# Removing TensorE's product on zeros from the units of a recurrence

### What does this kernel compute?

```python
def step(h, x_t):
    hid = jnp.broadcast_to(h[:, None, :], (Bn, Sn, Hn))
    combined = jnp.concatenate([hid, enc_hiddens], axis=2)
    score = jnp.tanh(jnp.einsum('bsk,kh->bsh', combined, W_att))
    score = jnp.einsum('bsh,h->bs', score, V_att[:, 0])
    attn = jax.nn.softmax(score, axis=-1)
    context = jnp.einsum('bs,bsh->bh', attn, enc_hiddens)
    inp = jnp.concatenate([x_t, context], axis=1)
    gz, gr, gh = jnp.split(inp @ Wi + b, 3, axis=1)
    rz, rr, rh = jnp.split(h @ Uh, 3, axis=1)
    z = jax.nn.sigmoid(gz + rz)
    r = jax.nn.sigmoid(gr + rr)
    hh = jnp.tanh(gh + r * rh)
    h_new = z * h + (1.0 - z) * hh
    return (h_new, h_new)
...
x = x + _L0_xcond_ref(_layernorm(x, axis=-1), ctx_1024, cond_1024, ...)
```

### What does the change do?

The product on zeros is no longer issued, and its buffer with the memset that filled it is gone. Units 64 to 99 keep their modulation product.

```diff
@@ -207,7 +207,6 @@
     with ExitStack() as ctx:
-        zeros = sbuf(ctx, nc, "zeros", [P, T], BF16)
         gx = sbuf(ctx, nc, "gx", [P, T, 3, B])
@@ -244,7 +243,6 @@
             @block.vector
             def _(e):
-                e.memset(zeros[:], 0.0).then_inc(s.halved, 1)
                 e.tensor_scalar(uh_h[:], uh[:, H * P:(H + 1) * P], 0.5, None, ALU.mult).then_inc(s.halved, 1)
@@ -331,8 +329,6 @@
                         e.matmul(k.ps[:, 6, 12 * l + 2 * at:12 * l + 2 * at + 2], mods[l][:, at * P:(at + 1) * P], k.condT,
                                  start=(n == MOD_UNIT), stop=True, skip_group_check=True).then_inc(s.modded, 1)
-                    else:
-                        e.matmul(sco[1 - b], zeros[:, 0:P], zeros[:], start=True, stop=True)
```

### Where does the old version spend its time?

The page is one execution under the profiler, slowest core; times in us unless marked ns, Lnnn a source line. Parts: engine busy times, 40 slices in busy tenths (PEclk is TensorE's granted clock), DMA queues, the critical chain, the costliest instruction groups (busy, mean ns, idle before and its releaser), DMA issues. The chain is left out here.

```text
span 4388.6 us, 84136 instructions
## 1 busy us (share of the span) xinstructions
PE 3820.0 (87%) x24206; PEld 2612.1 (60%) x24561; DVE 3167.8 (72%) x18983; ACT 2382.0 (54%) x8507; POOL 431.9 (10%) x342
## 2 busy tenths in 40 slices
PE   8999999999999998978888888888885347979888
PEld 7999999999999997723333333333333224634457
DVE  7999999999999998566666666666673555556543
ACT  5666666666666665436555555655553222246332
POOL 4000000000000000011111111111110010034310
PEclk9999999999999999979888888998887568989998
DMA  1000000000000000121222221211220004400001
GB/s 61 2 2 2 2 2 2 2 2 2 2 2 2 2 2 2 37 65 28 52 57 52 57 52 39 57 40 39 47 50 22 4 0 113 115 27 5 14 6 44
DMA packets 92097, 122.03 MB, mean 28 GB/s; under 512 B 28291, under 2 KB 75582, under 8 KB 91395
## 3 DMA queue, kind: packets, MB, share of 16 engines
q1 hardware_dynamic: 91651, 116.82, 10.5%
HBM read 85.42 MB, written 30.53 MB: 26 GB/s over the span
## 5 line engine op out<-in xcount | busy, mean ns | idle before, releaser
L1343 DVE TENSOR_REDUCE I-42397nmax<-ps 128x1 f32<-128x512 f32 x768 | 500.8, 686 | 200.9 <-PE ps L1011 191.0
L1231 ACT ACTIVATE I-42400prob<-ps 128x512 f32<-128x512 f32 x768 | 428.5, 595 | 235.3 <-remote 117.2
L343 ACT ACTIVATE I-206tanh_s<-ps 128x77 f32<-128x77 f32 x1024 | 241.4, 236 | 455.4 <-PE ps L314 455.4
L371 DVE SCALAR_TENSOR_TENSOR I-208junk<-I-204encw,I-207expo 128x77 f32<-128x77 f32 x2048 | 467.8, 228 | 0.6 <-ACT I-207expo L356 0.5
L323 PE MATMUL ps<-I-206tanh_s,I-49small 128*128 128x77 f32 x2048 | 454.7, 304 | 0.0
L351 ACT ACTIVATE I-212hh<-I-220gate_t,I-217pre,I-211rh 128x1 f32<-128x1 f32 x1024 | 395.5, 386 | 86.9 <-DVE I-217pre L366 2.5
L318 PE MATMUL ps<-I-201hist,I-205uh_h 128*128 128x128 f32 x2048 | 439.5, 296 | 0.0
L324 PE MATMUL ps<-I-201hist,I-49small 128*128 128x128 f32 x2048 | 439.5, 296 | 0.0
L1011 PE MATMUL ps<-I-64kS,I-63qS 96*128 96x512 bf16 x768 | 347.5, 472 | 88.8 <-DVE I-42397nmax L1343 57.4
L314 PE MATMUL ps<-I-201hist,I-49small 128*128 128x77 f32 x2048 | 405.2, 280 | 14.8 <-DVE I-201hist L422 2.3
L320 PE MATMUL ps<-I-201hist,I-49small 128*128 128x128 f32 x2048 | 393.9, 273 | 0.0
(11 more groups left out here) (558 smaller groups left out, 7899.1 us busy)
## 6 DMA issues: line engine op xcount, KB each, us to landing
I-63qS<-parts SPq DMA_DIRECT2D x96, 192.0 KB, 4.8
parts<-I-42409room SPq DMA_DIRECT2D x36, 384.0 KB, 2.6
parts<-I-42409room SPq DMA_DIRECT2D x36, 256.0 KB, 2.2
I-64kS<-parts SPq DMA_DIRECT2D x48, 192.0 KB, 5.0
I-62018spread<-gates_rows SPq DMA_DIRECT2D x24, 256.0 KB, 4.0
I-62019spread<-gates_rows SPq DMA_DIRECT2D x22, 256.0 KB, 4.0
I-62020spread<-gates_rows SPq DMA_DIRECT2D x22, 256.0 KB, 3.9
parts<-I-42409room SPq DMA_DIRECT2D x36, 128.0 KB, 1.8
```

What stands on the lines that cost most here:

```text
L371: e.scalar_tensor_tensor(junk[:, 2 * g + b, :], encw[:, g, b, :], 1.0, expo[:, b, :], ALU.mult, ALU.mult, accum_out=sums[:, b, g:g + 1]).t ...
L1231: e.activation(prob[:, tau % 2, j, :], k.ps[:, b, :], ACT.Exp, scale=scale).then_inc(free[b], 1)
L1343: e.tensor_reduce(nmax[:, U % HG, i, j:j + 1], k.ps[:, use[0], :], AX.X, ALU.max, negate=True).then_inc(free[use[0]], 1)
```

### How long did it take before?

| | before |
|---|---|
| median of 3 runs | 4392.65 us (4391.93 to 4393.95) |
| profiled execution | 4390.66 us, span 4388.6 us, mean granted clock 0.915 |
| recurrence | about 28 to 1738 us of the span |
| PE busy, 400 to 1600 us | 1189.17 of 1200 us |
| DVE busy, 400 to 1600 us | 1133.63 of 1200 us |
| ACT busy, 400 to 1600 us | 819.11 of 1200 us |
| L335 MATMUL, on zeros | x741 recorded, 280.8 us, 379 ns each |
| L335 LDWEIGHTS | x988 recorded |
| L314 MATMUL, attention | 280 ns each |
| L323 MATMUL, scores | 304 ns each |

### What happened to the run time?

Change in run time: +0.62%.

| | before | after |
|---|---|---|
| median of 4 runs | 4392.77 us (4391.93 to 4393.95) | 4420.19 us (4415.72 to 4422.34) |
| ratio | 1 | 1.0062, 95% interval 1.005 to 1.0074 |
| span of the profiled execution | 4388.6 us | 4418.2 us |
| first to last `hist` write of VectorE | 31.99 to 1737.49: 1705.50 us | 31.57 to 1761.16: 1729.59 us |
| mean granted clock | 0.915 | 0.914 |

The kernel became slower by 27.4 us. In the two profiled executions, 24.1 of the 29.6 us between the spans lie within the recurrence.

What follows compares the result with a forecast made beforehand. It took a VectorE-TensorE-ScalarE loop in the recurrence, not TensorE throughput, as the bound. Removed products and memset were off the path, leaving perhaps 0 to 5 us of earlier start: 4390 us, no change, range 4374 to 4404 us.

Steps and rivals of the forecast that it cites:

- The memset ran while VectorE waited anyway.: Ahead of the recurrence: the removed memset ran on VectorE while it waited for TensorE, so removing it was given no gain.
- The product is off the path.: In the recurrence on TensorE: the 988 products on zeros, 0.38 us each, fill slack, so removing them leaves the period unchanged.
- The earlier start: In each recurrence unit: the attention product's load might start perhaps 0 to 5 ns earlier, 0 to 5 us in all.
- TensorE may be granted 1.2 GHz.: Rival, recurrence: idle TensorE gets 1.2 GHz for long stretches, adding 0.29 us a unit, about 4690 us; chance of slower 0.16.
- The idle 0.2 us in each unit: In each recurrence unit: TensorE, without the product on zeros, would be idle about 0.2 us, which might lower its clock.

### Why was the prediction wrong?

**The main cause.** The change removes two things, a product on zeros in 988 of the recurrence's 1,024 units (one for each step and batch entry) on TensorE, and one memset on VectorE ahead of the recurrence. The part of the loss that is explained comes from the second. With the product gone and the memset kept the kernel took 4394.14 us, 1.0007 of the kernel before (interval 0.9998 to 1.0017), a difference that is not clear of noise. With the product kept and only the memset moved to another engine it took 4415.05 us, 24 us more than the kernel before in the same comparison (4390.83 us). The memset was one of VectorE's instructions, and without it every later one stands one place earlier. A unit of the recurrence has 16 of VectorE's instructions, so eight units have 128. Numbered from 0 through the execution, the write of the new state stands at place 63, modulo 128, in every eighth unit from unit 112 on; before, it stood at 64. At 63 it starts 0.21 us late, though its inputs are ready; 114 times this is 24.3 us, and the recurrence grew by 24.1 us (1705.50 to 1729.59). Sixteen small memsets in place of the one, a full unit of VectorE's instructions, kept the loss (4418.32 us) and moved each late write one unit earlier, again to place 63; eight, with which that place falls on an instruction in the middle of the unit, took it away (4392.02 us).

**"The memset ran while VectorE waited anyway."** This is the step that failed. It priced the memset by its own duration and gave nothing for its being an instruction. The duration was indeed off the path: the memset took 0.27 us at 18.66 us of the span, and VectorE's next work after that stage began at 28.51 us. But taking the instruction out of VectorE's stream cost 24 us, a term that the sum did not have at all.

**"The product is off the path."** This held within the recurrence. Ordinary units take 1.6648 us with it and without it. The attention product's load starts 0.27 us after the state's write in both. The earlier start, for which the prediction allowed 0 to 5 us in all, brought nothing that can be seen: in two runs of the same comparison, one without the product and one with it, ordinary units took 1.6638 us each.

**"TensorE may be granted 1.2 GHz."** This was the way to the other side that the prediction named, with a time of about 4690 us, and it did not come about: over the stretch from 400 to 1600 us the granted clock is 1.00, which is 2.4 GHz, in the kernel after and in the one with the product alone left out. The time did end on the slower side, by a way that the prediction did not have. In units 64 to 99, with a 2-column product in place of the one on zeros, the clock had stayed at 1.00, which left open whether the weight loads of that product kept it there; now there is neither, and the clock stays. The idle 0.2 us in each unit on which this step rested do not show either: with the product alone left out TensorE was busy for 1197.35 of these 1200 us, by the profile's modelled ends.

**The number.** Forecast were 4390 us and a range up to 4404; measured were 4420.19 us, 16 us above the range. Without the 24.3 us of late writes the time would have been about 4396 us, an estimate, and inside the range.

**What stays open.** First, what the late instruction waits for. Packets of instructions are the likely partner: the profile's page of the kernel after lists a queue (q14) with 256 of 8.2 KB each, and in the kernel after one of them starts 0.67 us (median) after each late write has begun. The kernel before has them too, also one every eight units, and loses nothing by it. They move with VectorE's stream: measured from the start of the nearest write, the packet comes 0.67 us after it in the kernel after, 0.17 us before it in the kernel before, 0.48 us before it with the eight small memsets, and one unit earlier, again 0.67 us after the late write, with the sixteen. On ScalarE a packet of this queue starts 0.64 us (median, kernel before) after each of the eight late starts of the tanh that makes the candidate state. That instruction, too, stands behind a separate wait, and it is late just where it is at place 63, modulo 128, of ScalarE's instructions.

```profile
q8 instruction: 183, 3.00, 0.3%
q14 instruction: 256, 2.10, 0.2%
```

The Trainium skill, page "Runtime: NRT & Kernel Launch", section "Instruction fetch mechanics", says that an engine's instructions are refilled in blocks of 16 KiB, which is 256 instructions, and that crossing a boundary is mostly hidden. That the cost is mostly hidden agrees with these runs, since two of the three places of the write that were tried cost nothing; the distance does not, since VectorE's late writes are 128 instructions apart, and the measurement decides here. That a crossing of blocks is the cause is argued from the distance of 128 and from the packets, and not shown. Second, that the place matters when it falls between the separate wait and the write is a reading of three places of the write (late at 63; not at 64, nor at 71) and of the tanh on ScalarE, and no run moved or removed the wait. Third, about 3 us: the kernel after lost 27.4 us and the one with the memset alone moved 24.2 us, and with the product gone and the memset kept the median was 3.3 us above that of the kernel before. In the profiled executions of the kernels before and after, 3.1 us of the difference lie between 3850 and 3900 us of the kernel before, in a stage that the change does not touch, and nothing was tried on it. The runs do not show whether the missing product has a part in it.

### What carries over to other kernels?

In a loop of thousands of short units that several engines pass on to each other, an instruction whose own 0.27 us lie off the path can be worth 0.6%: when something is removed, added or moved ahead of such a loop, look for a late instruction with a fixed period in units, and count the engine's instructions between two of them. A view of one line that gives idle time and number of waits finds it at once (2.9 us in 9 against 34.1 us in 123), while the mean duration of the write itself stays at 220 ns. To judge a change to such a kernel, run it also with a few idle instructions put ahead of the loop, and not a whole unit's worth (16 left the loss here, 8 removed it), so that an accident of place is not taken for the effect of the change. The cure for this one is one instruction more: with the memset kept the time is that of the kernel before, within noise.

### What did the runs show of the hardware that was not expected?

VectorE started one instruction in 128 about 0.21 us late where it was the write at the end of a dependent chain, behind a separate wait, with its inputs ready; one instruction more or eight more in front of it hid this wholly. ScalarE did the same at the same place of its own count, 63 modulo 128: its tanh behind a separate wait started about 0.28 us late in eight units of every kernel, the kernel before included.

TensorE kept the granted clock of 1.00 from 200 us on through the rest of the recurrence, with float32 products of 77 and 128 columns alone. In the unit shown after the change the attention product started at 901.24, 0.35 us after the product before it, where the others follow one another in 0.22 to 0.28 us.
